# Maxima of attention scores: joined tile by tile on GpSimd, split in four operations, against key rows of minus one

## The edit

The join keeps the positive maximum, each tile is joined when its own two reduces are done, the split takes four operations in place of five (nine operations in all become eight), and the constant rows beside the keys hold minus one.

```diff
-                pool.wait_ge(mx_used, 2 * TC * (b + 1))
-                m = neg_m[:, b % 2, :]
                 for u in range(TC):
-                    ch.did(nc.gpsimd.tensor_scalar(m[:, u:u + 1], mx[:, b % 2, 2 * u:2 * u + 1],
-                                                   mx[:, b % 2, 2 * u + 1:2 * u + 2], -1.0, ALU.max, ALU.mult))
+                    pool.wait_ge(mx_used, 2 * (TC * b + u + 1))
+                    ch.did(nc.gpsimd.tensor_scalar(m_top[:, u:u + 1], mx[:, b % 2, 2 * u:2 * u + 1],
+                                                   mx[:, b % 2, 2 * u + 1:2 * u + 2], None, ALU.max))
                 ch.settle()
                 if b > 0:
                     pool.wait_ge(mt_ready, b)
-                ch.step(nc.gpsimd.tensor_tensor(m_cols[:, 0:TC], m, zeros[:, :], ALU.add))
-                ch.step(nc.gpsimd.tensor_tensor(m_rest[:, :], m, m_cols[:, 0:TC], ALU.subtract))
+                ch.step(nc.gpsimd.tensor_tensor(m_cols[:, 0:TC], m_top[:, :], zeros[:, :], ALU.add))
+                ch.step(nc.gpsimd.tensor_tensor(m_rest[:, :], m_top[:, :], m_cols[:, 0:TC], ALU.subtract))
                 ch.step(nc.gpsimd.tensor_tensor(m_cols[:, TC:2 * TC], m_rest[:, :], zeros[:, :], ALU.add))
-                ch.step(nc.gpsimd.tensor_tensor(m_rest[:, :], m_rest[:, :], m_cols[:, TC:2 * TC], ALU.subtract))
-                nc.gpsimd.tensor_tensor(m_cols[:, 2 * TC:3 * TC], m_rest[:, :], zeros[:, :], ALU.add).then_inc(mp_ready, 1)
+                nc.gpsimd.tensor_tensor(m_cols[:, 2 * TC:3 * TC], m_rest[:, :], m_cols[:, TC:2 * TC], ALU.subtract)\
+                    .then_inc(mp_ready, 1)
...
-        "ones": np.ones((PARTS, H * KEYS), ml_dtypes.bfloat16),
+        "minus": -np.ones((PARTS, H * KEYS), ml_dtypes.bfloat16),
```

More of the change, by code:

```diff
@@ L139, in bank_of, with build @@
     return (n - 1) % 8
-def build(nc, x, mats, cols, rows, b2, gains, pick, tri, ones, w1, w2, w_in, w_out, out):
+def build(nc, x, mats, cols, rows, b2, gains, pick, tri, minus, w1, w2, w_in, w_out, out):
     with ExitStack() as ctx:
@@ L187, in build @@
         mx = sb("mx", [P, 2, 8])
-        neg_m = sb("neg_m", [P, 2, TC])
+        m_top = sb("m_top", [P, TC])
         m_rest = sb("m_rest", [P, TC])
@@ L311, in build @@
         gru_mix = sem("gru_mix")
-        ones_in = sem("ones_in")
+        minus_in = sem("minus_in")
         gru_done = sem("gru_done")
@@ L494, in _ @@
             for g in range(2):
-                sp.dma_start(k_all[g * GROUP + MROW:g * GROUP + KS, :, :].rearrange("p h n -> p (h n)"), ones[:, :])\
-                    .then_inc(ones_in, 16)
+                sp.dma_start(k_all[g * GROUP + MROW:g * GROUP + KS, :, :].rearrange("p h n -> p (h n)"), minus[:, :])\
+                    .then_inc(minus_in, 16)
             sp.wait_ge(proj_act, PROJ.n("K", C - 1))
@@ L1644, in _ @@
             pe.wait_ge(proj_act, PROJ.total)
-            pe.wait_ge(ones_in, 32)
+            pe.wait_ge(minus_in, 32)
             def project_out(c):
```

## The program it belongs to

```python
scores = jnp.einsum('bhqd,bhkd->bhqk', q, k) / jnp.sqrt(jnp.float32(dh))
attn = jax.nn.softmax(scores, axis=-1)
ctx = jnp.einsum('bhqk,bhkd->bhqd', attn, v)
```

## The kernel as it stood

| | |
|---|---|
| median, lowest, highest of 3 runs | 1179.56, 1178.85, 1183.61 us |
| span of the profiled execution | 1179.7 us |
| busy: PE, DVE, ACT, POOL | 1101.7, 909.8, 814.9, 347.7 us |
| L1079 reduces, 512 | 593.9 us busy, 1212 ns each |
| L814 exponentials, 340 + 344 + 340 | 185.7 + 187.8 + 185.6 us busy |
| L643 joins, 256 | 68.9 us busy, 287 ns each |

### Profiler output for the unedited kernel

One profiled execution on the slowest core, in us unless ns is written; L12 is line 12 of the kernel. 1 busy time (PEld: TensorE's weight loads), 2 busy tenths in 40 slices (PEclk: granted clock), 3 DMA queues, 4 the chain that ended last, 5 costly groups with the idle time before them and its releaser, 6 DMA issues.

```text
span 1179.7 us, 19442 instructions
## 1 busy us (share of the span) xinstructions
PE 1101.7 (93%) x6337; PEld 446.2 (38%) x6337; DVE 909.8 (77%) x1413; ACT 814.9 (69%) x1512; POOL 347.7 (29%) x852
## 2 busy tenths in 40 slices
PE   5979999999999999999999999999999988899990
PEld 2412222222222222222222235444444453799990
DVE  3589999999999999999999964433334878856665
ACT  2668888888888888888888874433333665345554
POOL 0366654225322253222322212000000000647662
PEclk9779999999999999999999999999999989999995
DMA  3313322032200222100201025110000000557764
GB/s 114 137 31 79 79 78 64 29 88 56 57 29 30 71 64 56 40 29 30 69 30 40 29 73 222 50 36 18 18 18 18 10 28 8 176 191 234 239 190 123
DMA packets 65495, 87.87 MB, mean 74 GB/s; under 512 B 28578, under 2 KB 39818, under 8 KB 64882
## 3 DMA queue, kind: packets, MB, share of 16 engines
q1 hardware_dynamic: 52434, 70.94, 18.9%
q0 software_dynamic: 10208, 13.45, 4.9%
q10 hardware_dynamic: 2758, 2.28, 0.6%
HBM read 60.83 MB, written 25.76 MB: 73 GB/s over the span
## 4 chain that ended last, share of the span: by engine, by line
PE 39%; issue 34%; POOL 19%; DVE 4%; DMA 2%; ACT 2%; POOLq 0%; SPq 0%; ACTq 0%; DVEq 0%
PE PS L1767 9%; PE PS L1757 9%; PE PS L1960 7%; POOL neg_m L643 6%; POOL big L456 4%; PE PS L1970 3%; POOL big L474 2%; PE PS L1532 1%; DVE mx L1079 1%; POOL m_cols L648 1%; POOL m_rest L649 1%; POOL m_cols L650 1%; POOL m_rest L651 1%; POOL m_cols L652 1%; PE PS L1916 1%
## 5 line engine op out<-in xcount | busy, mean ns | idle before, releaser
L1079 DVE TENSOR_REDUCE mx<-PS 128x1 f32<-128x1024 f32 x512 | 593.9, 1212 | 20.7 <-PE PS L1604 10.2
L1619 PE MATMUL PS<-big 59*128 59x512 bf16 x1024 | 294.9, 387 | 7.5 <-ACT xnT L814 1.8
L1604 PE MATMUL PS<-big 56*128 56x512 bf16 x1024 | 201.6, 385 | 16.3 <-DVE mx L1079 8.5
L814 ACT ACTIVATE xn<-PS 128x512 f32<-128x512 f32 x340 | 185.7, 604 | 27.0 <-PE PS L1619 27.0
L814 ACT ACTIVATE ctx_sb<-PS 128x512 f32<-128x512 f32 x344 | 187.8, 604 | 23.0 <-PE PS L1619 23.0
L814 ACT ACTIVATE xnT<-PS 128x512 f32<-128x512 f32 x340 | 185.6, 605 | 21.6 <-PE PS L1619 21.6
L1619 PEld LDWEIGHTS PS<-big 59*128 59x128 bf16 x1024 | 72.7, 93 | 322.1 <-ACT ctx_sb L814 97.1
L643 POOL TENSOR_SCALAR neg_m<-mx 128x1 f32<-128x1 f32 x256 | 68.9, 287 | 370.7 <-DVE mx L1079 370.7
L1209 DVE TENSOR_TENSOR ctx_sb<-big,PS 128x512 f32<-128x512 f32 x128 | 87.8, 687 | 116.3 <-PE PS L1767 70.4
L866 ACT ACTIVATE big<-PS,col_sb 128x512 f32<-128x512 f32 x128 | 87.8, 687 | 123.1 <-PE PS L1757 113.1
L702 POOL DMA_INDIRECT late<-xn_dram,gate_p x47 | 54.9, 1167 | 311.3 <-DVE gate_p L1410 274.3
(11 more groups left out here) (250 smaller groups left out, 1011.9 us busy)
## 6 DMA issues: line engine op xcount, KB each, us to landing
big<-in_w_in SPq DMA_DIRECT2D x47, 512.0 KB, 3.7
o_dram<-o_sum SPq DMA_DIRECT2D x64, 256.0 KB, 2.3
big<-parts_dram POOLq DMA_DIRECT2D x42, 128.0 KB, 4.6
w_bufs<-in_w SPq DMA_DIRECT2D x16, 256.0 KB, 2.6
big<-in_w_out SPq DMA_DIRECT2D x2, 2048.0 KB, 12.2
w_bufs<-o_dram SPq DMA_DIRECT2D x3, 1024.0 KB, 5.3
big<-parts_dram SPq DMA_DIRECT2D x62, 48.0 KB
big<-m_dram SPq DMA_DIRECT2D x128, 3.0 KB
```

What stands on the lines that cost most here:

```text
L814: nc.scalar.activation(probs[i % SLOTS][:, r, :], PS[:, SB + n % SLOTS, :], ACT.Exp, scale=DH ** -0.5).then_inc(exp_done, 1)
L1079: v.tensor_reduce(mx[:, b % 2, 2 * u + half:2 * u + half + 1], PS[:, MB + 2 * half:MB + 2 * half + 2, :].rearrange("p b n -> p (b n)"), AX ...
L1604: mm = pe.matmul(PS[:, MB + 2 * half + k, :], q_all[rows_of, h, t * P:(t + 1) * P], k_all[rows_of, h, half * CH:(half + 1) * CH], start=Tr ...
L1619: pe.matmul(PS[:, SB + n % SLOTS, :], k_all[rows_of, h, at:at + P], q_all[rows_of, h, qc * CH:(qc + 1) * CH], start=True, stop=True).then_ ...
```

## On the chip

The kernel now needs 0.86% more time.

The changed kernel takes 1193.38 us (median of four runs, 1187.03 to 1195.67), the kernel before 1181.4 us (median of four, 1178.85 to 1183.61). The ratio is 1.0086 with a 95% interval of 1.0058 to 1.0113: slower by 0.86%, or 1181.4 x 0.0086 = 10.2 us. The forecast was 1 us faster.

The account below looks back on a forecast made before the run. The prediction took the loop between PE and ACT to bound settled blocks, gaining 0 us there; 0.28 us at the start plus about 0.7 us elsewhere made 1.0 us, so 1179.56 - 1.0 = 1178.6 us, range 1175.0 to 1182.0 us.

Parts of the forecast that it names:

- In a settled block what bounds the attention is the loop between PE and ACT, not the DVE: Settled attention blocks: the DVE may be about 0.24 us late per step at no cost, covering its 0.16 us wait.
- the rival that the 0.16 us come back in all 64 blocks: Attention blocks, if the DVE is the real limit: 10.2 us faster, 1169.3 us; chance of over 0.5% faster 0.08.
- The split ends about 1.1 us earlier: GpSimd after a block's last reduce: three joins, 0.81 us, and one split operation, 0.28 us, leave; the transpose stops waiting.
- In a settled block I count 0 us of it, as ACT releases the PE last.: Settled attention blocks: the earlier end of the split saves 0 us of kernel time.
- only the one operation does: 0.28 us: Block at 77.21 us, transpose waiting 2.50 us for late GpSimd: joins gain nothing, the dropped split operation gains 0.28 us.
- I add about 0.7 us, an estimate, for the few blocks where the DVE is late beyond the slack.: Few blocks with the DVE later than its slack: an estimated gain of about 0.7 us.
- GpSimd now wakes in the middle of the reduces and lengthens them: Slower case, DVE reduces: 0.1 us beyond the slack in each of 64 blocks, 1186 us; over 0.5% slower 0.05.
- the order of the waits shifts: Alternative in the same slower case: 0.1 us beyond the slack in each of 64 blocks, 6.4 us, giving 1186 us.

## Afterwards

### Why the prediction was wrong

The forecast was 1178.6 us, 1.0 us faster than 1179.56, with 5% for a loss of over 0.5%. Measured were 1193.38 us against 1181.4, a loss of 0.86% (0.58 to 1.13).

The main cause is how far one transfer goes out ahead of another. GpSimd issues two loads of the next chunk's query rows right behind the last operation of the split. When the split ended earlier, these loads went out earlier too, but the DVE's transpose stayed where it was, behind the two reduces of the next tile, and with it the store of the maxima. The lead of the loads over the store grew from 0.34 to 1.17 us, and the time from the store to SyncE's next issue from 1.4 us to 4.3 us, and, in the two blocks where the gather of the outputs was under way as well, from 2.7 and 1.4 us to 7.1 and 7.7 us. The PE then stood for up to 4.5 us for the maxima rows. With the loads made to wait for the transpose, and nothing else taken from the change, the kernel took 1180.51 us against 1181.72, ratio 0.9988 (0.9967 to 1.0009): all of the loss came back. With the old GpSimd code and only the transpose moved one reduce later, so that the lead was mostly 1.3 us and more, it took 1202.6 us, 1.66% longer; but there each store was also 1.2 us later, and the two effects were not taken apart.

The late store also moved the gather. SyncE issues in order, so where it waited 4.3 us for one store, the gather behind it came later, and nearer to the next store: 1.37 and 1.44 us ahead of it in place of 3.32 and 4.02 us. How much of the 7.1 and 7.7 us comes from the gather being nearer, and how much from the loads, no run separates. With the loads held back the gathers led by 2.7 and 3.4 us, and those stores took 5.4 and 2.2 us.

Point by point:

- "In a settled block what bounds the attention is the loop between PE and ACT, not the DVE", so that the DVE's wait of 0.16 us for GpSimd costs nothing. Right where no store is held up long. The period of a block is 9.76 us after and 9.75 us before, though the wait for GpSimd is gone; the DVE waits 0.23 us for the PE in its place. This also rules out the rival that the 0.16 us come back in all 64 blocks.
- "The split ends about 1.1 us earlier", by three joins and one operation. The size was right. The loads start when the split ends, and stood 0.11 us ahead of the transpose before and 410.79 - 409.84 = 0.95 us after; the transpose itself comes about 0.25 us earlier against the reduces, as it had started 0.16 us behind the reduce before it and now overlaps that reduce's end. 0.84 + 0.25 = 1.1 us. The step that failed is the next one, "In a settled block I count 0 us of it, as ACT releases the PE last." It asked who waits for the end of the split and found one engine with slack. It didn't ask what GpSimd starts next, although the issue of the loads stood in the trace 0.34 us before the store. In place of 0 us the runs showed stores that take 2.9 us longer where such loads go out and up to 6.3 us longer (7.74 in place of 1.44) beside the gather, and a loss of 10.2 us.
- At the start, where GpSimd is late, "only the one operation does: 0.28 us". Not shown: from the first reduce to the second transpose both traces of the changed kernel took 0.3 us less than the 23.49 us before, but four other traces with rows of minus one took 0.8 to 1.6 us more. That the first number is near 0.28 us may be luck.
- "I add about 0.7 us, an estimate, for the few blocks where the DVE is late beyond the slack." One such place is seen, and it is the last block, where no reduces of a next block stand behind GpSimd's work: the last transpose waited 2.60 us for GpSimd before and waits 1.52 us after, and the step up to it fell from 9.76 to 8.91 us. It did not shorten the whole: from the first reduce to the scan behind the last transpose the kernel before takes 686.47 - 53.72 = 632.75 us, and the one with the change and the loads held back 683.09 - 50.31 = 632.78 us.
- Slower, if "GpSimd now wakes in the middle of the reduces and lengthens them". This was the wrong way to a loss. A reduce takes 1214 ns after and 1212 ns before, and the run with the loads held back has the same joins and no loss. The other half of that passage, that "the order of the waits shifts", names no transfer and puts 0.1 us on each of 64 blocks, where most blocks lost nothing and a few lost up to 4.3 us.
- Either part of the change alone is enough for a loss. The joins tile by tile alone cost 0.55% (0.35 to 0.75) at a lead of 0.89 us, the shorter split alone 0.73% (0.44 to 1.02) at 0.41 us. Saving 0.28 us on GpSimd was enough to make the stores late.

Few of the late stores cost much. In the second and third chunk 14 blocks issue such loads, and in 11 of them the store was late in the first trace of the changed kernel. The maxima run two blocks ahead of the scores, and a store of 4.3 us fits in that distance: with the loads moved three blocks on, away from the gather, twelve stores of 4.1 to 4.5 us left the step from one transpose to the next at 9.76 us, but for two pairs of 9.97 and 9.64 us. The cost that can be seen comes where a third transfer is there. In the first trace of the changed kernel the step from one transpose to the next was 263.82 - 251.73 = 12.1 us and 424.90 - 410.79 = 14.1 us in the two blocks with the gather, and 11.6 us in the block after the second, in place of 9.76 us: 2.3 + 4.3 + 1.9 = 8.5 us. From the first reduce to the scan the attention took 689.81 - 50.55 = 639.26 us, 6.5 us more than before, as its early blocks and its last one were a little shorter. In a second trace the stores behind the gathers took 9.6 and 8.2 us, and the execution 1199.61 us. With the loads moved away from the gather the loss fell to 0.38% (0.11 to 0.64). It is not zero; in its trace one pair of loads met SyncE's spread of the inverted softmax sums over the partitions, the store there took 7.3 us, and the two steps at it took 12.6 and 11.2 us, 4.3 us more than two of 9.76.

A part of the longest stalls is the PE's clock. The matmul that ends the wait of 4.52 us takes 0.60 us, where those of the settled blocks take 0.39 us. Right behind that wait, from 423 to 426 us, the granted clock is 0.50, the level of 1.2 GHz, and from 430 us on it is 1.00 again, the level of 2.4 GHz; from 418 to 423 us the PE had been busy for 0.5 us. Over the 80 us around the stall the mean is 0.96, and in the second trace it is 0.94 and 0.96 around the two stalls, in place of 1.00. At the first gather of the first trace, where the wait was 2.93 us, the clock stayed at 1.00.

Why the store is late was not tried by a run of its own; the rows point to it. Away from the gather and the spread, the store lands 4.6 to 4.9 us after the first of the two loads goes out where the lead is 0.40 to 0.90 us, and 5.4 to 5.8 us after it where the lead is 1.10 us or more. Such a load takes 4.6 or 4.7 us at the median to land, and the second goes out about 0.65 us behind the first. So at a short lead the small store is reported at about the time at which the first load is done, and at a longer lead at about the time at which the second is. One kernel shows both: with the joins tile by tile alone, leads of about 0.9 us gave 3.75 to 3.95 us and leads of 1.10 us 4.26 and 4.41 us. The Trainium skill, page "DMA: Bandwidth & Descriptors", section "Queues, rings and completion order", says that the write that increments a transfer's semaphore "lands only after every earlier write from that SDMA engine, across its queues". The loads are on the queue of GpSimd and the store on that of SyncE, and the trace agrees: at a lead of 1.17 us the store was reported after 4.3 us and not after 1.4. The runs put the switch between 0.34 and 0.40 us of lead.

Left open: the six traces of kernels with rows of minus one reach the first reduce at 49.5 to 51.3 us, the two with rows of one at 53.7 and 54.3 us. Between 40 and 50 us the clock was granted at 0.66 to 1.00 with minus one and at 0.50 and 0.52 with one. The instructions up to there are the same, and the rows alone were not tried. The ratios of all kernels with rows of minus one hold this earlier start, 2.4 us or more, so the loss within the attention can be larger than the ratio shows: with the joins alone the attention took 689.03 - 49.61 = 639.42 us, 6.7 us more than before, where the span was 1184.0 - 1179.7 = 4.3 us longer. That holding the loads back repairs the attention itself is seen in its 632.78 us against 632.75. The first trace after the change has a span only 5.5 us above that before, while the medians differ by twice as much: the traced execution, 1187.03 us, was the fastest of its four.

### What to carry to other kernels

When an operation off the critical path ends earlier, look at what its engine issues next, and how far ahead of the transfers of other queues that will now go out. A small transfer that others wait for should be issued ahead of large ones that nobody waits for yet, by a semaphore and not by a margin of a third of a microsecond. Holding the large loads back until the transpose is done took the whole loss away here, though it left the change itself without a measurable gain.

### What the runs showed of the hardware

- With no gather or spread under way, a store of 8 KB from SyncE took 1.4 us to the next issue when GpSimd's two loads of 128 KB went out 0.34 us ahead of it or 0.27 us behind, and 3.8 to 4.6 us when they went out 0.40 to 1.5 us ahead. Between the two lies a step of 0.06 us. The smaller loads of the first chunk (L456) led by 1.13 to 1.24 us in the changed kernel and did no such thing: 1.8 to 2.9 us, against 1.9 to 2.5 us before at a lead of 0.34 us.
- The delay shrinks as the lead grows beyond that: in the kernel with the late transpose leads of about 1.3 us gave 4.2 us, leads of about 2.1 us 3.2 to 3.5 us. The end stays tied to the loads: 4.6 to 4.9 us after the first one's issue up to a lead of 0.90 us, 5.4 to 5.8 us after it from 1.10 us on.
- A third transfer in flight, 1.3 to 2.4 us ahead of the store and with the loads ahead of it as well, brings the same store to 6.4 to 9.6 us, and its time then differs between executions of one kernel, 7.1 and 9.6 us for the same block.
- Loads behind the store don't protect it from another transfer ahead of it. With the loads 0.27 us behind, gathers 2.7 and 3.4 us ahead gave 5.4 and 2.2 us; with the loads 0.12 us behind, a spread 1.7 us ahead gave 4.5 us.
